# Sorted rows turned back as two rounded halves and joined by VectorE; one more sorted column in every ninth half of layer 1

### What is the reference?

```python
def _L1_gnn_ref(soft_label, e, src, dst):
    seg_max = jax.ops.segment_max(e[:, 0], dst, num_segments=N)
    ex = jnp.exp(e[:, 0] - seg_max[dst])
    a = ex / jax.ops.segment_sum(ex, dst, num_segments=N)[dst]
    return jax.nn.elu(jax.ops.segment_sum(soft_label[src] * a[:, None], dst, num_segments=N))

def _L2_gnn_ref(h, theta_w, theta_b, phi_w, phi_b, src, dst):
    e = (h[dst] - h[src]) @ theta_w.T + theta_b + (h @ phi_w.T + phi_b)[src]
    return jax.ops.segment_max(e, dst, num_segments=N_NODES)
...
x = x + _L1_gnn_ref(relu(_layernorm(x)), edge_weight1, src, dst)
x = x + _L2_gnn_ref(relu(_layernorm(x)), L2_gnn_theta_w, ..., src, dst)
```

### What was edited?

A scope is turned back in two halves of the rounded type f32r. ScalarE rounds `sorted_rows` to `rows_high`, VectorE keeps the remainder in `rows_low`, and one product of 96 columns replaces one f32 product of 48. VectorE adds the two halves of the product while it writes them into the ring; ScalarE no longer copies. `sorted_rows` has one buffer in place of two, the steps of placing move a little, and layer 1 has one more scope in every ninth half: 108 scopes, and 40 gathers fewer. Some start-up semaphores are merged.

```diff
-EXTRA_HALVES = {1: (1, ()), 2: (3, (2,))}
+EXTRA_HALVES = {1: (9, (8,)), 2: (3, (2,))}
...
-        SCOPE_AT[l] = [at - ahead for at in even]
-
-    PLACE_AT = {l: [max(then - 3, CH * SCOPES[scope][0] - 6) for scope, then in zip(LAYER_SCOPES[l], at[1:] + [at[-1] + 3])]
+        placed = [CH * SCOPES[scope][0] - 2 for scope in scopes]
+        SCOPE_AT[l] = [max(at - ahead, after) for at, after in zip(even, [-CH * SCOPE, -CH * SCOPE] + placed)]
+
+    PLACE_AT = {l: [max(then - 4, CH * SCOPES[scope][0] - 5) for scope, then in zip(LAYER_SCOPES[l], at[1:] + [at[-1] + 3])]
                 for l, at in SCOPE_AT.items()}
...
-        turn_onehot = over("slot_onehot end", "S", "turn_onehot", [P, SCOPE, SCOPE, P], f32)
+        turn_onehot = over("slot_onehot end", "S", "turn_onehot", [P, SCOPE, SCOPE, P], f32r)
+        rows_split = over("turn_onehot end", "S", "rows_split", [P, SCOPE, 2, D], f32r)
+        rows_high, rows_low = (rows_split[:, :, i, :] for i in range(2))
...
-        sorted_rows = over("slot_row end", "K", "sorted_rows", [P, 2, SCOPE, D], f32)
+        sorted_rows = over("slot_row end", "K", "sorted_rows", [P, SCOPE, D], f32)
...
-                def place_scope(k, l=l):
-
-                    act.wait_ge(scope_turned, SCOPES_BEFORE[l] + k + 1)
...
-                    act.activation(G4[:, slot:slot + n, j, 0:D], turned[:, 0:n * D].rearrange("p (u d) -> p u d", d=D), ACT.Copy)\
-                       .then_inc(scope_placed, 1)
+                def round_rows(k, l=l):
+
+                    act.wait_ge(rows_reduced, 2 * (SCOPES_BEFORE[l] + k + 1))
+                    if SCOPES_BEFORE[l] + k:
+                        act.wait_ge(scope_turned, SCOPES_BEFORE[l] + k)
+                    act.activation(rows_high, sorted_rows[:, :, :], ACT.Copy).then_inc(rows_rounded, 1)
...
-                        for k in [k for k, at in enumerate(PLACE_AT[l]) if at == step]:
-                            place_scope(k)
                         for k in scopes_at(l, step, TURN[0]):
+                            round_rows(k)
                             mark_turn(k, range(0, 2))
...
-                    pe.wait_ge(rows_reduced, 2 * (SCOPES_BEFORE[l] + k + 1))
+                    pe.wait_ge(rows_halved, SCOPES_BEFORE[l] + k + 1)
...
-                        last = pe.matmul(turned[:, u * D:(u + 1) * D], turn_onehot[:, t, u, :], sorted_rows[:, k % 2, t, :],
+                        last = pe.matmul(turned[:, u, :, :], turn_onehot[:, t, u, :], rows_split[:, t, :, :],
                                          start=t == 0, stop=t == SCOPE - 1)
...
                 def reduce_rows(k, l=l):
 
                     dve.wait_ge(scope_summed, SCOPES_BEFORE[l] + k + 1)
-                    if k >= 2:
-                        dve.wait_ge(scope_turned, SCOPES_BEFORE[l] + k - 1)
+                    if SCOPES_BEFORE[l] + k:
+                        dve.wait_ge(rows_halved, SCOPES_BEFORE[l] + k)
...
+                def keep_low(k, l=l):
+
+                    dve.wait_ge(rows_rounded, SCOPES_BEFORE[l] + k + 1)
+                    dve.tensor_tensor(rows_low, sorted_rows[:, :, :], rows_high.bitcast(f32), ALU.subtract)\
+                       .then_inc(rows_halved, 1)
+
+                def place_scope(k, l=l):
+
+                    dve.wait_ge(scope_turned, SCOPES_BEFORE[l] + k + 1)
+                    half, j = SCOPES[LAYER_SCOPES[l][k]]
+                    slot, n = half * CH % RING, min(CH, NCH - half * CH)
+                    if half >= 2:
+                        dve.wait_ge(rows_taken[l], CH // 2 * (half - 1))
+                    dve.tensor_reduce(G4[:, slot:slot + n, j, 0:D], turned[:, 0:n, :, :].rearrange("p u i d -> p u d i"),
+                                      AX, ALU.add).then_inc(scope_placed, 1)
...
                         for k in scopes_at(l, step, REDUCE):
                             reduce_rows(k)
+                        for k in [k for k, at in enumerate(PLACE_AT[l]) if at == step]:
+                            place_scope(k)
+                        for k in scopes_at(l, step, TURN[0]):
+                            keep_low(k)
```

More of the change, by code:

```diff
@@ L311, in build @@
         slot_onehot = over("K", "S", "slot_onehot", [P, 2, SLOTS, P], f32r)
-        turn_onehot = over("slot_onehot end", "S", "turn_onehot", [P, SCOPE, SCOPE, P], f32)
-        place_onehot = over("turn_onehot end", "S", "place_onehot", [P, SCOPE, P], bf16)
+        turn_onehot = over("slot_onehot end", "S", "turn_onehot", [P, SCOPE, SCOPE, P], f32r)
+        rows_split = over("turn_onehot end", "S", "rows_split", [P, SCOPE, 2, D], f32r)
+        rows_high, rows_low = (rows_split[:, :, i, :] for i in range(2))
+        place_onehot = over("rows_split end", "S", "place_onehot", [P, SCOPE, P], bf16)
         slot_values = over("place_onehot end", "S", "slot_values", [P, SCOPE, SLOTS], bf16)
@@ L370, in build @@
         scope_sum = pScope[:, :, :].rearrange("p t c -> p (t c)")
-        turned = pH1[0][:, 0:SCOPE * D]
+        turned = pH1[0][:, 0:SCOPE * 2 * D].rearrange("p (u i d) -> p u i d", i=2, d=D)
         work = pH2[0]
@@ L417, in build @@
         wq_made = sem("wq_made")
-        idx4_in = sem("idx4_in")
         G4_zeroed = sem("G4_zeroed")
@@ L424, in build @@
         pick_stored = sem("pick_stored")
-        iota_set = sem("iota_set")
         rank_counted = sem("rank_counted")
@@ L495, in build @@
         scope_placed = sem("scope_placed")
+        rows_rounded = sem("rows_rounded")
+        rows_halved = sem("rows_halved")
         turned_out = per_layer("turned_out", STREAMED)
@@ L617, in _ @@
                 if l == 0:
-                    sp.dma_start(idx4, src4_in).then_inc(idx4_in, 16)
+                    sp.dma_start(idx4, src4_in).then_inc(idx_in, 16)
                 rows_view = prefix[l].rearrange("(n p j) d -> n p (j d)", p=P, j=TJ)
@@ L794, in _ @@
                       channel_multiplier=PICK_GROUPS).then_inc(node_id_set, 1)
-            pool.iota(iota_i[:, 0:P], pattern=[[1, P]], base=0, channel_multiplier=0).then_inc(iota_set, 1)
-            pool.iota(iota_i[:, P:P + 1], pattern=[[1, 1]], base=1, channel_multiplier=1).then_inc(iota_set, 1)
+            pool.iota(iota_i[:, 0:P], pattern=[[1, P]], base=0, channel_multiplier=0).then_inc(node_id_set, 1)
+            pool.iota(iota_i[:, P:P + 1], pattern=[[1, 1]], base=1, channel_multiplier=1).then_inc(node_id_set, 1)
             pool.memset(ident[:, :], 0.0).then_inc(ident_set, 1)
@@ L828, in _ @@
                 if l == 1:
-                    pool.wait_ge(idx4_in, 16)
+                    pool.wait_ge(idx_in, 32)
                     pool.wait_ge(G4_zeroed, 1)
@@ L1544, in _ @@
             link(dve.memset(carry_scan[:, 0:1], -BIG))
-            dve.wait_ge(iota_set, 2)
+            dve.wait_ge(node_id_set, 5)
             for i in range(2):
@@ L1760, in reduce_rows @@
                     dve.wait_ge(scope_summed, SCOPES_BEFORE[l] + k + 1)
-                    if k >= 2:
-                        dve.wait_ge(scope_turned, SCOPES_BEFORE[l] + k - 1)
+                    if SCOPES_BEFORE[l] + k:
+                        dve.wait_ge(rows_halved, SCOPES_BEFORE[l] + k)
                     for ts in (slice(0, 2), slice(2, SCOPE)):
-                        dve.tensor_reduce(sorted_rows[:, k % 2, ts, :],
+                        dve.tensor_reduce(sorted_rows[:, ts, :],
                                           pScope[:, ts, 0:SPAN * D].rearrange("p t (b d) -> p t d b", d=D),
                                           AX, ALU.max).then_inc(rows_reduced, 1)
+                def keep_low(k, l=l):
[10 more added lines that the diff above has]
+                                      AX, ALU.add).then_inc(scope_placed, 1)
                 def turn_in(d, l=l):
```

### Where does the old version spend its time?

The page is one execution under the profiler, slowest core; times in us unless marked ns, Lnnn a source line. Parts: engine busy times, 40 slices in busy tenths (PEclk is TensorE's granted clock), DMA queues, the critical chain, the costliest instruction groups (busy, mean ns, idle before and its releaser), DMA issues.

```text
span 7392.8 us, 107737 instructions
## 1 busy us (share of the span) xinstructions
PE 6278.6 (85%) x33032; PEld 4961.4 (67%) x33032; DVE 5448.2 (74%) x7602; ACT 3494.3 (47%) x7219; POOL 5400.2 (73%) x5687
## 2 busy tenths in 40 slices
PE   0799999999769888888479999999129999999995
PEld 0577777777557777777468888888116777677774
DVE  6888888888778777777666667777557777777773
ACT  5144444444336666666544445555115555555552
POOL 7777777777767777777766666777777777777776
PEclk9999999999868888888678999999569999999996
DMA  9366666666535555555334444555225555555552
GB/s 338 85 168 160 157 156 155 156 155 155 143 80 125 118 120 121 118 124 119 81 81 115 116 119 126 137 137 132 50 64 141 143 143 143 143 144 142 144 141 82
DMA packets 1085919, 975.11 MB, mean 132 GB/s; under 512 B 583086, under 2 KB 831400, under 8 KB 1085256
## 3 DMA queue, kind: packets, MB, share of 16 engines
q1 hardware_dynamic: 885508, 765.05, 36.6%
q0 software_dynamic: 183184, 160.61, 13.9%
q10 hardware_dynamic: 16692, 42.58, 1.5%
HBM read 601.42 MB, written 366.23 MB: 131 GB/s over the span
## 4 chain that ended last, share of the span: by engine, by line
PE 29%; POOL 28%; issue 10%; DVE 3%; DMA 2%; ACT 1%; SPq 0%; POOLq 0%; DVEq 0%; ACTq 0%
POOL G L847 23%; PE pScope L1219 9%; PE pEven L1245 6%; PE pScope L1133 4%; POOL R L868 2%; PE pEven L1335 2%; DMA G<-table,idx 2%; PE pScope L1210 1%; POOL R_hidden L868 1%; PE pT L1321 1%; POOL first_rows L808 1%; PE pScope L1354 1%; PE pScope L1342 1%; PE pEven L1342 1%; PE pEven L1285 1%
## 5 line engine op out<-in xcount | busy, mean ns | idle before, releaser
L847 POOL DMA_INDIRECT G<-table,idx x2770 | 2614.8, 944 | 849.7 <-issue 816.0
L847 POOL DMA_INDIRECT G<-table,e_dst x2218 | 2093.7, 944 | 849.1 <-issue 652.6
L1661 DVE TENSOR_TENSOR_SCAN K<-mask_f,K,pT 48x512 f32<-48x512 bf16 x782 | 1005.5, 1286 | 764.6 <-PE pT L1321 616.6
L1219 PE MATMUL pScope<-h_high,slot_onehot 128*128 (+1 forms) x2964 | 1264.8, 427 | 0.0
L977 ACT ACTIVATE K<-pT 48x512 f32<-48x512 f32 x782 | 461.6, 590 | 1550.1 <-PE pT L1321 1537.1
L1219 PE MATMUL pScope<-h_low,slot_onehot 128*128 (+1 forms) x2964 | 1168.7, 394 | 0.0
L1245 PE MATMUL pEven<-sorted_rows,turn_onehot 128*128 128x48 f32 x7296 | 1009.8, 304 | 87.4 <-ACT turn_onehot L1035 86.5
L1245 PEld LDWEIGHTS pEven<-sorted_rows,turn_onehot 128*128 128x128 f32 x7296 | 982.8, 220 | 94.0 <-ACT turn_onehot L1035 92.9
L1764 DVE TENSOR_REDUCE sorted_rows<-pScope 128x96 f32<-128x960 f32 x456 | 504.7, 1148 | 452.6 <-PE pScope L1233 447.0
L1321 PE MATMUL pT<-ident,G 128*112 128x128 f32 x3128 | 482.8, 277 | 408.5 <-DMA G<-table,idx 405.3
L1354 PEld LDWEIGHTS pScope<-ident,S 128*128 128x128 f32 x3128 | 498.1, 203 | 373.7 <-issue 360.7
(11 more groups left out here) (270 smaller groups left out, 10863.8 us busy)
## 6 DMA issues: line engine op xcount, KB each, us to landing
prefix<-O_hidden SPq DMA_DIRECT2D x390, 512.0 KB
mask_f<-same_row SPq DMA_DIRECT2D x392, 256.0 KB
prefix<-O SPq DMA_DIRECT2D x194, 512.0 KB
mask_f<-slot_rows SPq DMA_DIRECT2D x228, 416.0 KB
G<-first_rows SPq DMA_DIRECT2D x784, 96.0 KB
mask_f<-place_rows SPq DMA_DIRECT2D x228, 256.0 KB
G<-table,idx POOLq DMA_INDIRECT x2770
first_rows<-zeros ACTq DMA_DIRECT2D x14, 2688.0 KB, 16.6
```

What stands on the lines that cost most here:

```text
L847: pool.indirect_dma_start(rows[:, slot, j, 0:widths[l]], None, table[l], bass.IndirectOffsetOnAxis(ap=at[:, n, j:j + 1], axis=0))\
L1219: pe.matmul(out, slot_onehot[:, k % 2, slot, :], part[:, bass.ds(row, SPAN_BYTES)].bitcast(f32r), start=False, stop=False)
L1661: dve.tensor_tensor_scan(K[r, c.slot, :], mask_of(c, r), pT[c.slot % 2][r, :], K[r, (c.slot - 1) % RING, CHUNK - 1:CHUNK], ALU.mult, ALU.add)\
```

### How long did it take before?

| | before |
|---|---|
| median of three executions | 7393.57 us |
| profiled execution, its own time | 7395.24 us |
| span of the profile | 7392.8 us |
| busy: TensorE / weight loads / VectorE / ScalarE / GpSimd | 85% / 67% / 74% / 47% / 73% |
| mean granted TensorE clock | 0.904 of full |
| chain that ended last, by engine | TensorE 29%, GpSimd 28%, issue 10%, VectorE 3% |
| chain that ended last, largest lines | gathers (line 847) 23%, slot sums (line 1219) 9%, turns (line 1245) 6% |

### What did the forecast say?

GpSimd's gathers were taken to bound layer 1, TensorE layer 2 until gathers bound it too. Layer 1's 35 to 40 us and layer 2's about 90 us, 128 together, took 7393.6 to about 7265 us, range 7215 to 7345 us.

### What happened to the run time?

Change in run time: -1.2%.

The changed kernel takes 7304.77 us, the median of four executions (7302.05 to 7306.78), against 7393.82 us before on the same chip: a ratio of 0.988 with a 95% interval of 0.9863 to 0.9897, 89 us less. The profiled execution took 7306.07 us with a span of 7304.3 us; its mean granted clock is 0.896.

What follows compares the result with a forecast made beforehand.

Steps and rivals of the forecast that it cites:

- The two terms: Whole kernel: layer 1 gives 35 to 40 us of its 50, layer 2 about 90 us of 137.
- TensorE bounds layer 2 at 10.17 us for each scope: Layer 2: TensorE is 95 to 99% busy; a scope falls from 10.17 us to about 9 us with a shorter turn.
- ScalarE's wait for the ring: Claim that ScalarE stops waiting for the ring before it marks the turns; no size was given.
- the gathers become the bound: Layer 2 after the change: gathers at 1.25 us each set the pace; 97 us can be won in three stretches.
- The turn's size: TensorE's turn in each scope: half the instructions, widened to 96 columns, 1.8 to 2.6 us instead of 3.61.
- The gathers as the floor: Layer 1: GpSimd's gathers bound it, 321 filling 400 us; 40 fewer of 1173 give at most 50 us.
- VectorE's load: Subtraction and joining reduction add 0.75 us per scope: about 13 of 14.4 us per layer 1 half, 8.7 of 10 per layer 2 scope.
- layer 1 gives 35 to 40 us of its 50: Layer 1: 40 gathers fewer are worth at most 50 us, of which 35 to 40 us are won.
- VectorE stands behind TensorE's turn: Rival: each turn holds VectorE 2.5 us; layer 1 costs 88 us more, kernel 7432 us; chance of slower 0.07.

### Why was the prediction right in its total and wrong about layer 1?

**The total.** Forecast were 7265 us, in a range of 7215 to 7345 us; 7304.8 us were measured, 89 us less than before instead of 128. The two terms were both off: layer 1 was to give 35 to 40 us and lost 41, layer 2 was to give about 90 us and gave 126. The errors, some 78 us one way and 36 us the other, cancel in part, and that is luck. Faster was given a chance of 0.87, and faster it is, by 1.2%.

**The main cause of the outcome** is a wait of ScalarE that the change takes away in layer 2. Before, ScalarE placed a scope into the ring before it marked the next turn (made its one-hot matrices) and stood at the placing until VectorE had read the slot (7.75 us in one case). TensorE waited for the marks and worked at a lower granted clock behind the wait. With ScalarE's order alone swapped in the kernel before, marks first, layer 2 went from 1439.9 to 1342.4 us and the kernel from 7395.1 to 7299.2 us. Of these 97 us 31 are idle time of TensorE, and 66 are the same 8580 product instructions done in 1336 instead of 1402 us, at a mean granted clock of 0.99 instead of 0.94. The shorter turn brings the last 30 us: with the f32 turn but VectorE placing, layer 2 took 1343.6 us, with the split turn 1313.7 us. These shares hold for this order of the two steps; the shorter turn with ScalarE still placing first was not run.

**The step that TensorE bounds layer 2 at 10.17 us for each scope, so that the shorter turn brings the gain, had the engine right and the time wrong.** TensorE was busy for 1402 of the layer's 1440 us. But 10.17 us in each of 130 scopes is 1322 us: the other 118 us are 38 us of idle time and, for the most part, work at a lower clock, which counts as busy. With the waits gone the f32 turn still fills TensorE and lets 318 gathers through in 400 us, of 321 at full rate. The prediction named ScalarE's wait for the ring in one sentence and gave it no price; it was worth 97 us. That the gathers become the bound came true: 321 in 400 us.

**The turn's size was right.** 1.8 to 2.6 us were estimated for it; 16 products of 96 columns took 1.97 us in layer 2 and 2.19 us in layer 1. The Trainium skill, page "FP8 and Floating Point Precision", section "TensorE Precision Notes", says that true FP32 takes four passes through the array while the reduced form is truncated on reading. The trace agrees in direction: one f32 product is two records where one f32r product is one, and 3.61 us became 1.97 us with twice the columns. It shows no passes.

**The gathers as the floor were right.** They follow at 1.249 us; 1133 of them make 1415 us, and layer 1 took 1416.2 us with its scopes at other steps (below). The 40 gathers fewer are worth their 50 us, but only with such a schedule.

**VectorE's load was nearly right and was not the bound.** 0.75 us more in each scope were estimated and 0.90 us measured (0.36 for the subtraction, 0.54 for the placing). "Tight, but below the gathers" holds: in the schedule with the full gather rate VectorE is busy for 353 of 400 us.

**The step "layer 1 gives 35 to 40 us of its 50" failed.** It lost 41 us. The step looked at busy times and not at the steps of the schedule. With 108 scopes spread evenly over 98 halves, scopes start 4 to 10 steps ahead of their half, where they started 4 ahead before, while a placing cannot come earlier than its ring slot allows. So it stands up to 5 steps behind the reduction of the next scope. The turned rows have one buffer; the next turn waits for the placing (130.9 us of TensorE's idle time in layer 1), behind it in TensorE's order waits the sum of a later scope, and behind that VectorE. With all scopes and all work kept and each scope of layer 1 started one step later, that wait fell to 53.0 us, layer 1 went from 1505.4 to 1442.0 us and the kernel to 7242.8 us. With ten scopes spaced to nine halves besides, the wait was gone, and layer 1 took 1416.2 us and the kernel 7217.6 us. So the schedule of the extra scopes is shown as the cause; that the loss passes through the one buffer is read from the traces, since no run gave that buffer a second one. With the 98 scopes of before put back, each 4 steps ahead, layer 1 took 1466.7 us, the floor of its 1173 gathers, and the kernel 7266.9 us.

**The rival, "VectorE stands behind TensorE's turn", had the right engines and the wrong link.** It priced a wait of 2.5 us at each turn. In layer 1 VectorE's placings waited 37.8 us for turns, 0.35 us for each of 108, and its subtractions 116.3 us for the rounding behind them. Two buffers of rounded rows took most of the second wait away (26.7 us left) and brought back 24 us only. By the traces the larger link runs the other way: TensorE waits for VectorE's placing. The length of the turn counts because it lies in this loop: with the f32 turn, placed by VectorE in the same schedule, layer 1 took 1594.5 us, 89 us more, although VectorE had less to do. That a swap of two loops was enough fits strict order on an engine. The Trainium skill, page "Perfetto Trace Analysis", section "Tensor Engine Instruction (MATMUL, LD_WEIGHTS)", notes that ScalarE, VectorE and GpSimd run their work strictly first in, first out. The trace agrees: the placing and the eight marks after it stood behind one wait of 7.75 us.

**What stays open.** One step less of lead brings 63 us when the count of late placings asked for 40. The loss goes more nearly with the wait for the placing: 130.9, 53.0 and 0 us of wait in the three schedules, 90, 27 and 1 us above the gathers' floor. A second buffer for the turned rows would cut the loop itself and show its share; it was not tried.

### What carries over to other kernels?

Before a busy engine's work is priced, multiply its steady period by the count and compare with the layer's time. Here 130 x 10.17 us is 1322 us of 1440, and a swap of two loops brought back 97 of the missing 118 us, most of them time in which TensorE had counted as busy at a lower clock. When work is added by starting items earlier, write down for each item which step frees the place its result goes to. An item that starts early and is delivered late holds its single buffer, and through the order of the engines everything behind it. Idle time in front of one instruction is no proof of cost (152.5 us before the subtractions cost nothing with 98 scopes; with 108, taking away 90 of 116.3 us brought back 24): change the wait and look at the engine that sets the pace.

### What did the runs show of the hardware that was not expected?

- A product in the rounded type with 96 columns costs 1.97 / 16 = 0.12 us with its weight load, an f32 product of 48 columns 3.61 / 16 = 0.23 us (layer 2). Twice the columns in the rounded type are cheaper than the f32 form.
- A wait can cost TensorE twice. The f32 turn at 4436 us of the kernel before began after a wait of 2.16 us and took 7.06 us instead of 3.61, at a granted clock of 0.50 (1.2 GHz of 2.4); in the changed kernel a turn took 3.40 us at a mean granted clock of 0.54 after a wait of 3.42 us, against 1.97 us. Not every wait does: the turn after a wait of 2.79 us took 2.19 us at 0.87. In sum, layer 2's 8580 product instructions took 1402 us at 0.94 with 38 us of idle time among them, and 1336 us at 0.99 with 7 us. Over the whole changed kernel the mean granted clock was lower than before (0.896 against 0.904), and it was faster all the same.
